# Value tiles of 128 rows, VectorE's order, and the first positions of the second stage in a fusion of text and image tokens

## The edit

Values: five tiles of 128 tokens (the last has 104) are projected per group in place of eight items of 77. VectorE adds the bias into a ring of three tiles, `v_out`, and DMAs copy the rows of each item, in one or two pieces, to its slot in `v_tok`.

Order on VectorE: an item's normalised heads are computed before the keys, and in places with both norms the second norm goes ahead of the last keys. The scale of the scores moves from the keys into the causal mask.

Start: token and position rows are gathered tile by tile, the first group is embedded tile by tile, the second group's rows are added later, at the end of step -1, and the loads of the second layer wait for the first group's gathers.

Between the stages: the joint weights are prepared among the last image tiles, the last three image tiles run among the first item's positions, and positions and left positions of the first items are written before the last three image stores. The positions have two buffers, and each copy waits for the write of two items before. The wait for all stores comes after this.

```diff
+VALUE_AT = {0: (0, 2), 2: (0, 3), 3: (0, 4), 6: (1, 0), 7: (1, 1)}
...
+        def value_pieces(i):
+
+            out, at_ = [], i * TXT
+            while at_ < (i + 1) * TXT:
+                k = min(128 - at_ % 128, (i + 1) * TXT - at_)
+                out.append((at_ // 128, at_ % 128, k, at_ - i * TXT))
+                at_ += k
+            return out
...
+        def value_moved(engine, n):
+
+            engine.wait_ge(v_in[n % RING].sem, 16 * v_pieces[n % RING][n // RING + 1])
...
-        steps = range(-3, B)
+        steps = range(-1, B)
...
             load_layer(0)
+            for j in range(NTL):
+                sp.wait_ge(emb_in[j].sem, 48)
             load_layer(1)
...
+            def move_value(n):
+                s, i = n // G, n % G
+                need(sp, pv_ps, 0, n - RING + 1)
+                for j, p0, k, r0 in value_pieces(i):
+                    need(sp, v_sb, s, j + 1)
+                    sp.dma_start(v_tok[r0:r0 + k, n % RING, :, :].rearrange("p h e -> p (h e)"),
+                                 v_out[p0:p0 + k, (NTL * s + j) % 3, :, :].rearrange("p h e -> p (h e)")).then_inc(v_in[n % RING].sem, 16)
+
+            for t in range(-1, STEPS):
+                for i in range(G):
+                    if 0 <= G * t + i + 1 < G * STEPS:
+                        move_value(G * t + i + 1)
+                    for l in range(2, LAYERS):
+                        if (t, i) == (GROUPS * (l - 1) + 1, 5):
+                            need(sp, h_ok, GROUPS * (l - 1) - 1, NTL)
+                            load_layer(l)
...
+            for e in range(EMBED_LAST - 3, EMBED_LAST):
+                store_image(e)
+            write_positions(0)
+            write_left(0)
+            for e in range(EMBED_LAST, ETL):
+                store_image(e)
...
             def weighted(n):
 
-                pe.wait_ge(v_sb.sem, min(n + 3, G * STEPS))
+                value_moved(pe, n)
+                pe.wait_ge(v_sb.sem, valued_by[(n + 3) // G, (n + 3) % G])
...
-            def value(s, i):
-                l = s // GROUPS
-                cols = slice(i * TXT, (i + 1) * TXT)
-                need(pe, aT_sb, s, i - 2)
-                mm(bank[4][0:TXT, 0:D], hT[:, s % 2, 0, cols], wa[:, l % 2, A_V:A_V + D], start=True, stop=False)
-                mm(bank[4][0:TXT, 0:D], hT[:, s % 2, 1, cols], wa[:, l % 2, A_V + D:A_V + 2 * D],
-                   start=False, stop=True).then_inc(v_ps.sem, 1)
+            def value(s, j, n):
+                m, l = tile_rows(j), s // GROUPS
+                cols, out = slice(128 * j, 128 * j + m), bank[4][0:m, 0:D]
+                pe.wait_ge(wa_in[l % 2].sem, 16 * (l // 2 + 1))
+                pe.wait_ge(tr_sb.sem, 2 * transposed["h", s, j] + 2)
+                need(pe, aT_sb, 0, min(n - 2, G * STEPS))
+                need(pe, v_sb, s, j)
+                mm(out, hT[:, s % 2, 0, cols], wa[:, l % 2, A_V:A_V + D], start=True, stop=False)
+                mm(out, hT[:, s % 2, 1, cols], wa[:, l % 2, A_V + D:A_V + 2 * D], start=False, stop=True).then_inc(v_ps.sem, 1)
...
+            need(pe, xt_ok, 2, 0)
+            turn(2)
+            need(pe, eu_ok, 16, 0)
+            need(pe, tw_ok, 6, 0)
+            position_pair(0, 0)
+            embed_tile(EMBED_LAST)
+            position_pair(0, 1)
+            embed_tile(EMBED_LAST + 1)
...
-            def value(s, i):
-                l, n = s // GROUPS, G * s + i
-                need(dve, v_ps, s, i + 1)
-                need(dve, pv_ps, 0, n - RING + 1)
+            def value(s, j):
+                m, l, k = tile_rows(j), s // GROUPS, NTL * s + j
+                need(dve, v_ps, s, j + 1)
+                if k >= 3:
+                    for n in items_of(k - 3):
+                        value_moved(dve, n)
...
                     if is_group(t):
                         mask_scores(t, i)
+                    if 0 <= n - 3 < G * STEPS:
+                        attend(n - 3)
                     if i == 1 and is_group(t):
                         keys(t, 1)
                     if i == 5 and is_group(t + 1):
                         keys(t + 1, 0)
-                    if 0 <= n - 3 < G * STEPS:
-                        attend(n - 3)
                     if i in PROJECT_AT and is_group(t + PROJECT_AT[i][0]):
                         first_norm(t + PROJECT_AT[i][0], PROJECT_AT[i][1])
+                    if i == 6 and is_group(t - 1):
+                        second_norm(t - 1, 1)
                     if i == 1 and is_group(t):
                         last_keys(t, 1)
                     if i == 4 and is_group(t + 1):
                         last_keys(t + 1, 0)
-                    if i == 6 and is_group(t - 1):
-                        second_norm(t - 1, 1)
+                    if i in VALUE_AT and is_group(t + VALUE_AT[i][0]):
+                        value(t + VALUE_AT[i][0], VALUE_AT[i][1])
...
-                    if i == G - 1 and t in (0, 1):
+                    if i == G - 1 and t in (-1, 0, 1):
                         embed(2 + t)
...
+                if u == 0:
+                    text_over(dve)
+                    dve.wait_ge(pads.sem, PADS)
```

More of the change, by code:

```diff
@@ L226, in early_fusion @@
         last_ps, q_last_sb, k_last_sb = sig("last_ps", 2), sig("q_last_sb", 4), sig("k_last_sb", 4)
-        v_ps, v_sb = sig("v_ps", G), sig("v_sb", G)
+        v_ps, v_sb = sig("v_ps", NTL), sig("v_sb", NTL)
+        v_in = [sig(f"v_in{r}", 16) for r in range(RING)]
         s_ps, masked, biased, maxed, expd = (sig("s_ps", G), sig("masked", G), sig("biased", G), sig("maxed", G),
@@ L265, in early_fusion, with embedded @@
                         transposed[which, t + lag, j] = len(transposed)
+        valued_by, count = {}, 0
+        for t in range(-1, STEPS + 2):
+            for i in range(G):
+                valued_by[t, i] = count
+                count += i in VALUE_AT and is_group(t + VALUE_AT[i][0])
+        def embedded(s, j):
+            return j + 1 if s == 0 else NTL + s
         def turn_bank(which, j):
@@ L271, in tile_rows, with embed_bank @@
             return min(128, GT - 128 * j)
+        def embed_bank(e):
+            return e % 2 if e < 16 else 6 - e % 2
         def embed_rows(e):
@@ L289, in early_fusion, with items_of @@
         text_pieces = [sum(len(pieces(g * GT + 128 * j, tile_rows(j), TXT, IMG)) for j in range(NTL)) for g in range(GROUPS)]
+        def value_pieces(i):
[5 more added lines that the diff above has]
+            return out
+        v_pieces = [[0] for r in range(RING)]
+        for n in range(G * STEPS):
+            v_pieces[n % RING].append(v_pieces[n % RING][-1] + len(value_pieces(n % G)))
+        def items_of(k):
+            first, j = G * (k // NTL), k % NTL
+            return range(first + 128 * j // TXT, first + (128 * j + tile_rows(j) - 1) // TXT + 1)
+        def value_moved(engine, n):
+            engine.wait_ge(v_in[n % RING].sem, 16 * v_pieces[n % RING][n // RING + 1])
         def text_over(engine):
@@ L542, in write_left @@
                                      ).then_inc(left_written[q % 2].sem, 16)
+            def move_value(n):
[6 more added lines that the diff above has]
+            for t in range(-1, STEPS):
+                for i in range(G):
+                    if 0 <= G * t + i + 1 < G * STEPS:
[4 more added lines that the diff above has]
+                            load_layer(l)
+                    if i == 5 and t >= STEPS - 2:
+                        for j in range(NTL):
+                            store_text(t - STEPS + 2, j)
+            for j in range(NTL):
+                store_text(GROUPS - 2, j)
+            need(sp, v_ps, STEPS - 1, NTL)
+            sp.dma_start(prep[:, 0:P_W], w_prep).then_inc(prep_in.sem, 16)
+            for t in range(2):
+                for i in range(G):
+                    for e in EMBED_AT.get((t, i), ()):
+                        load_patches(e + PAT)
+                        if e >= 3:
+                            store_image(e - 3)
+                    if (t, i) in TILES_IN_AT:
+                        need(sp, s_ps, STEPS - 1, G)
+                        sp.wait_ge(h_stored[0].sem, 16 * text_pieces[0])
+                        for r in range(3):
+                            sp.wait_ge(e_out[r].sem, 16 * e_pieces[r][1])
+                    for k in TILES_IN_AT.get((t, i), ()):
+                        load_tile(k)
+                    if i in DOWN_AT and STEPS + t + DOWN_AT[i][0] == STEPS - 1:
+                        store_text(GROUPS - 1, DOWN_AT[i][1])
+            for e in range(EMBED_LAST - 3, EMBED_LAST):
[4 more added lines that the diff above has]
+                store_image(e)
             def read_positions(n):
@@ L559, in store_result @@
                 sp.dma_start(out_rows[first:first + rows_of(k), :], yj[0:rows_of(k), k % 3, :]).then_inc(y_out[k % 3].sem, 16)
+            need(sp, h_ok, STEPS - 1, NTL)
+            need(sp, gelu_ok, STEPS - 1, 12)
+            read_positions(0)
```

(156 more changed lines are left out.)

227 lines of the change are left out of this document (93 added, 134 removed).

## What the kernel has to compute

```python
# text, five layers, D = 192, H = 12, HD = 16
qkv = h @ c_attn_w[i] + c_attn_b[i]
w = einsum('bhqd,bhkd->bhqk', q, k) * scale
w = w * causal + -10000.0 * (1.0 - causal)
w = w + ext_mask
p = softmax(w, axis=-1)
a = einsum('bhqk,bhkd->bhqd', p, v) @ c_proj_w[i] + c_proj_b[i]
n = layernorm(h + a, ...)
h = layernorm(n + gelu(n @ c_fc_w[i] + c_fc_b[i]) @ mlp_proj_w[i] + mlp_proj_b[i], ...)
# image: patches @ W.T + b, with a class token, layernorm
# joint: layernorm, attention over 159 tokens with shifted position scores, residual, feed-forward
```

## Where the time went without the edit

| what | before |
|---|---|
| device time, median of 3 | 1953.61 us (1952.14 to 1956.68) |
| the profiled execution | 1956.59 us, span 1954.8 us |
| TensorE busy | 1850.8 us (95%) |
| VectorE busy | 1501.3 us (77%) |
| ScalarE busy | 1336.1 us (68%) |
| GpSimd busy | 1302.3 us (67%) |
| mean granted TensorE clock | 0.981 |

### One profiled run, no edit

The page is one execution under the profiler, slowest core; times in us unless marked ns, Lnnn a source line. Parts: engine busy times, 40 slices in busy tenths (PEclk is TensorE's granted clock), DMA queues, the critical chain, the costliest instruction groups (busy, mean ns, idle before and its releaser), DMA issues. The chain is left out here.

```text
span 1954.8 us, 65819 instructions
## 1 busy us (share of the span) xinstructions
PE 1850.8 (95%) x24910; PEld 1386.4 (71%) x24910; DVE 1501.3 (77%) x3818; ACT 1336.1 (68%) x3002; POOL 1302.3 (67%) x1746
## 2 busy tenths in 40 slices
PE   5899999999999999999999999878899999999988
PEld 3677777777777777777777777754566666666666
DVE  3789988888988898988899888566756666666552
ACT  1377777777777778777777777227677677767762
POOL 4788778778787777877787777543645554554343
PEclk8799999999999999999999999989999999999999
DMA  7000000100001000010000000347655656465520
GB/s 240 10 12 2 2 3 2 55 2 3 2 3 56 2 2 2 2 56 2 2 3 2 9 12 10 101 139 201 181 152 141 165 154 167 128 178 146 146 59 19
DMA packets 99892, 125.63 MB, mean 64 GB/s; under 512 B 7373, under 2 KB 87515, under 8 KB 95185
## 3 DMA queue, kind: packets, MB, share of 16 engines
q1 hardware_dynamic: 98382, 118.96, 22.1%
q0 software_dynamic: 1200, 2.46, 0.4%
HBM read 66.88 MB, written 54.51 MB: 62 GB/s over the span
## 5 line engine op out<-in xcount | busy, mean ns | idle before, releaser
L614 POOL TENSOR_TENSOR sc_all<-sc_all,ext_all 77x924 f32<-77x924 f32 x160 | 316.9, 1981 | 39.2 <-DVE sc_all L1706 37.6
L854 ACT ACTIVATE pT<-bank 77x462 f32<-77x462 f32 x320 | 159.0, 546 | 167.5 <-PE bank L1065 166.8
L911 ACT ACTIVATE ej<-ej,mn 128x159 f32<-128x159 f32 x480 | 198.3, 419 | 47.8 <-DVE mn L1884 47.6
L1706 DVE TENSOR_TENSOR sc_all<-bank,cst 77x924 f32<-77x924 f32 x160 | 178.0, 1113 | 62.0 <-PE bank L1055 61.7
L1143 PE MATMUL bank<-wc,gel 128*128 128x192 f32 (+1 forms) x1200 | 216.8, 331 | 5.4 <-DVE qk_all L1763 3.3
L1143 PEld LDWEIGHTS bank<-wc,gel 128*128 128x128 f32 (+1 forms) x1200 | 196.8, 187 | 14.8 <-issue 10.4
L619 POOL TENSOR_TENSOR sc_all<-sc_all,mx 77x924 f32<-77x924 f32 x80 | 138.6, 1732 | 82.8 <-DVE mx L1711 82.7
L1711 DVE TENSOR_REDUCE mx<-sc_all 77x12 f32<-77x924 f32 x160 | 175.8, 1099 | 0.3 <-POOL sc_all L614 0.2
L1065 PE MATMUL bank<-cst,sc_all 77*77 77x77 f32 x1920 | 162.8, 235 | 9.0 <-DVE sc_all L1706 9.0
L1065 PEld LDWEIGHTS bank<-cst,sc_all 77*77 77x77 f32 x1920 | 158.2, 151 | 17.8 <-issue 11.0
L848 ACT ACTIVATE sc_all<-sc_all 77x924 f32<-77x924 f32 x160 | 156.0, 975 | 1.3
(11 more groups left out here) (187 smaller groups left out, 5065.0 us busy)
## 6 DMA issues: line engine op xcount, KB each, us to landing
pos_scratch<-pos_out SPq DMA_DIRECT2D x128, 285.0 KB, 4.4
pos_in<-pos_scratch SPq DMA_DIRECT2D x32, 954.0 KB, 5.4
pos_scratch<-pos_left SPq DMA_DIRECT2D x64, 142.5 KB, 3.2
pos_in<-pos_scratch SPq DMA_DIRECT2D x32, 238.5 KB, 6.3
row<-in_rows SPq DMA_DIRECT2D x5, 672.0 KB, 5.2
pat<-in_patches SPq DMA_DIRECT2D x21, 153.0 KB
qk_all<-h_in SPq DMA_DIRECT2D x32, 96.0 KB
out<-yj SPq DMA_DIRECT2D x32, 96.0 KB
```

The source lines that it names most:

```text
L614: nc.gpsimd.tensor_tensor(sc[:, k, :, :], sc[:, k, :, :], e.broadcast_to([TXT, NH, TXT]), ALU.add).then_inc(biased.sem, 1)
L854: nc.scalar.activation(pT[:, 6 * half:6 * half + 6, :].rearrange("p h k -> p (h k)"), bank[half][0:TXT, 0:6 * TXT], ACT.Identity).then_inc ...
L911: nc.scalar.activation(e, e, ACT.Exp, bias=mn[:, p, k:k + 1], scale=-1.0, accum_out=dn[:, p, k:k + 1]).then_inc(ex_ok.sem, 1)
L1706: V.tensor_tensor(dst, src, msk, ALU.mult).then_inc(masked.sem, 1)
```

## Timing with the edit

Run time stayed within half a per cent, up by 0.34%.

The changed kernel takes 1960.9 us (median of 9 runs, 1959.1 to 1965.74) beside 1954.59 us for the kernel before (9 runs): ratio 1.0034, 95% interval 1.0022 to 1.0045. It is slower by a third of a per cent. The profiled execution took 1960.41 us, span 1958.6 us, granted TensorE clock 0.98.

The account below looks back on a forecast made before the run. The prediction took TensorE to set the pace in the text layers, with VectorE about 10% behind. Savings of 39 (text), 14 (between stages), 6 (start) and 2 us (joint stage) sum to 61 us, giving 1893 us, range 1868 to 1924.

Parts of the forecast that it names:

- TensorE sets the pace in the text: Text layers, 90 to 1290 us: TensorE busy 1163.87 of 1200 us, so it sets the pace; text saves about 39 us.
- six matmuls fewer save 2.0 us a group: Text values: ten matmuls a group instead of sixteen, saving about 2.0 us a group, 40 us over twenty groups.
- VectorE, 10% behind TensorE, should not take over the lead: Text layers: VectorE, busy 1057.44 us, loses three additions a group, 21 us in all, and stays behind TensorE.
- 8 us taken off for new waits: Text layers: VectorE comes nearer to TensorE, so 8 us are subtracted from the saving.
- its 50.7 us of waiting for TensorE: Text layers: VectorE's mask of the scores stands idle 50.7 us for TensorE, taken as showing TensorE's pace.
- fuller tiles cost little: Text value matmuls: their length follows the 192 columns, which stay, so fuller tiles add little; no separate figure.
- of the waits for the normalised heads, 7 us go: Text value matmuls: five waiting places instead of eight save some 0.4 us a group, 7 us in all.
- the copies' latency is hidden: Text value copies between buffers: issued one item ahead, read about three items later, so their latency should be hidden.
- they queue behind loads and each item waits for its values: Issuing queue, strongest slower case: about 1 us an item, 160 us in all, so 2050 us; slower given 0.08.
- 6 us were predicted: Start: embedding tile by tile, with the second layer's loads held back, saves an estimated 6 us.
- the positions return 14 us earlier: Between the stages: positions written ahead of the last stores return some 14 us earlier, against 16.03 us without computing.
- two position buffers save 2 us in the joint stage: Joint stage: alternating position buffers save about 2 us.

## Looking back

### Why the prediction was wrong

The prediction was 1893 us, 61 us faster; the change measured 1960.9 us against 1954.59, slower by 0.34% (0.22 to 0.45). The main cause: of the eight places of a group, one for each item, the change takes the value matmuls out of 1, 4 and 5, where TensorE then only waits for trips through VectorE and ScalarE that end as late as before, and it puts four waits before each remaining tile. A steady group went from 59.37 to 59.75 us.

- Predicted: TensorE sets the pace in the text, so six matmuls fewer save 2.0 us a group, 40 us in all. This is the step that failed. The matmuls did go: TensorE's busy time per steady group fell from 58.24 to 56.55 us. But the group grew by 0.38 us, and TensorE's idle time in it rose from 1.13 to 3.20 us. A busy share of 97% says that TensorE has work in front of it, not that the end of each place hangs on that work. The matmuls stood in gaps of the loop scores, mask, transposes, copies, feed-forward; without them TensorE waited 1.00 us for ScalarE in place 5, 0.82 us for VectorE in place 4 and 0.75 us for ScalarE in place 1 of each group. The three places gave 0.09, 0.00 and 0.15 us. In the kernel before, with the value matmuls of just these three places cut to 16 of 192 columns, they gave the same to 0.01 us. And with the change's five tiles moved into places 0, 1, 2, 4, 5, places 1, 4 and 5 took theirs in at no cost, three of the others gave time, the group fell to 58.37 us and the kernel ran at 0.9903 (0.9886 to 0.9921) of the time before.
- Predicted: VectorE, 10% behind TensorE, should not take over the lead, with 8 us taken off for new waits. The 8 us were too small, and the 10% is an average: in the kernel before, VectorE already had no idle stretch over 0.15 us in places 0 and 1, and its 50.7 us of waiting for TensorE, which the prediction took as a sign of TensorE's pace, came 82 times in 135 items. With the value matmuls of items 0, 6 and 7 cut down in the kernel before, places 6 and 7 gave 0.33 us each and place 1 took 0.28 us back, waiting for VectorE's normalised heads; place 0 gave nothing, since its heads came 0.3 us later too. So even matmuls removed in better places would not have been worth 40 us: with the five tiles in places 0, 1, 2, 4, 5 a group took 1.00 us less than in the kernel before (58.37 against 59.37), half of the 2.0 predicted.
- Predicted: fuller tiles cost little. The tiles themselves do, but the new code has four waits before each instead of one. Places 2, 3 and 7 became longer by 0.2 us each; with three of the four waits left out, they were within 0.05 us of the kernel before, the group took 59.24 us and the kernel ran at 0.9977 (0.9966 to 0.9988). In the trace of place 2 the weight load stands behind 0.38 us of idle time ("issue") and its matmul behind 0.17 us. The Trainium skill, "TensorE: Matmul & The Clock Gate", section "Architectural detail: the array is 16× 32×32, not 1× 128×128", says that TensorE's queue can pull weight loads ahead of matmuls in flight; the trace agrees where no chain of waits stands before the load (the second load of a tile began at 641.57 us, under the matmul that ran from 641.33), and shows the lead missing where one does.
- Predicted: of the waits for the normalised heads, 7 us go. They fell from 16.5 to 7.6 us in 1000, but this too was time that TensorE then waited elsewhere; nothing of it shows in the group. VectorE's new order of jobs and the scale in the mask had no run of their own. They leave no trace in the places: the change without the three waits and the kernel before with the matmuls of places 1, 4 and 5 cut, which has the old order, agree within 0.05 us in each.
- Predicted: the copies' latency is hidden; the kernel is slower only if they queue behind loads and each item waits for its values. In the steady groups no wait for a copy shows on TensorE, as predicted. The queue did appear once: the first copies were issued after all the early loads and VectorE waited 11.1 us for one. Of the start's lead of 9.8 us (6 us were predicted) 3.3 us were left at the second group. With those loads issued one by one behind the copies the second group led by 12.1 us and the kernel ran at 0.9985 (0.9974 to 0.9997).
- Predicted: the positions return 14 us earlier. The 16 us without computing before the joint stage went, but other waits took their place: counted from the last text item, the scores of the first joint item came 4.0 us earlier than before, and 5.2 us were lost by the second item's. VectorE's program asks for two later tiles ahead of the first item's additions, and their loads stood behind the positions. With these loads put ahead, the second item followed after 14.5 us, not 17.6, and the kernel ran at 1.0016 (1.0005 to 1.0028), which is not clear of the change's 1.0034 (1.0022 to 1.0045).
- Predicted: two position buffers save 2 us in the joint stage. From the second joint item's scores to the last one's 561.5 us passed, not 561.9.

The terms outside the steady groups are less well known: in two kernels whose code is the same through the whole text, the changed one and the one with the tiles loaded ahead, the start's lead was 9.8 and 8.2 us and the second group's 3.3 and 5.8 us. They are known to some 2 us, while the length of a group repeats to 0.05 us.

### What to carry to other kernels

An engine that is 97% busy can still have places in its program where work is free, and taking work out of them is worth nothing: before a removal is priced, each place should be read for what ends it without that work (here the gap between the transposes and the feed-forward matmul, set by ScalarE). When a tiling has fewer pieces than places, put the pieces where the engine would wait, and drop them where it never does. A second engine that is 9% less busy on average can still have no idle time in some places, as VectorE in places 0 and 1, and what is saved ahead of those is lost there. New waits and new transfers are part of the price: state only waits that earlier ones don't imply, and keep small urgent copies ahead of bulk loads on the queue they share.

### What was not expected of the hardware

Three waits that were long satisfied cost TensorE 0.17 us in each of three places (2, 3 and 7), where the weight load behind them came 3.63 us after the place began with them and 3.46 us without, and nothing in the two others: in place 0 the load came after 3.73 us and in place 6 after 4.52 us with them and without (the places took 8.28 and 7.13 us either way).

At the start the issuing of six patch loads took 8.89 us of the queue's time, one of them alone 3.92 us, behind eleven other loads that were issued in 0.33 to 0.52 us each. Eight small value copies behind them took 0.57 to 1.21 us each to issue, 6.5 us in all, while in the steady groups no wait for a copy shows on TensorE.
